# Attention on one core: the reciprocals of the row sums move to the head of VectorE's step

### What does this kernel compute?

```python
scores = jnp.where(local_mask[None, None], scores, -jnp.inf)
attn_local = jnp.einsum('bhqk,bhkd->bhqd', jax.nn.softmax(scores, axis=-1), v)
scores_g = jnp.einsum('bhqd,bhgd->bhqg', q, k_g) * scale
attn_global = jnp.einsum('bhqg,bhgd->bhqd', jax.nn.softmax(scores_g, axis=-1), v_g)
gate = jax.nn.sigmoid(hidden_states @ Wg + bg).reshape(b, 1, t, 1)
out = (1.0 - gate) * attn_local + gate * attn_global
```

### What was edited?

In VectorE's step, `invert` moves from behind the two maxima to the front. No instruction is added, removed or resized, and every wait stays with its instruction.

```diff
             def step(i, s):
+                if exists(i, s):
+                    invert(i, s + 1)
                 if exists(i, s + 8):
                     maxima(i, s + 9)
                     maxima_global(i, s + 9)
-                if exists(i, s):
-                    invert(i, s + 1)
                 if exists(i, s + 8):
                     lower_global(i, s + 9)
                 if exists(i, s):
                     weigh(i, s + 1)
                 if exists(i, s + 4) and by(s + 4) == BY_DVE:
                     low(i, s + 4)
                 if exists(i, s):
                     outputs(i, s + 1)
```

### What did one profiled run look like?

One profiled execution on the slowest core, in us unless ns is written; L12 is line 12 of the kernel. 1 busy time (PEld: TensorE's weight loads), 2 busy tenths in 40 slices (PEclk: granted clock), 3 DMA queues, 4 the chain that ended last, 5 costly groups with the idle time before them and its releaser, 6 DMA issues. The chain is left out here.

```text
span 2880.3 us, 86837 instructions
## 1 busy us (share of the span) xinstructions
PE 2541.6 (88%) x26699; PEld 2160.5 (75%) x26700; DVE 1702.2 (59%) x4722; ACT 1597.8 (55%) x3504; POOL 1697.8 (59%) x1910
## 2 busy tenths in 40 slices
PE   6659999999998994888888888878849999999998
PEld 5438888888887553777777777746637888888887
DVE  7853333333333784999999999958833333333332
ACT  6734333444443563889898898846713433344443
POOL 6754445445454453888888888846735445445554
PEclk9659999999999997999999999989969999999999
DMA  9624444444444796444444444326514444444444
GB/s 260 221 58 74 77 77 73 75 77 76 75 77 72 186 227 135 95 94 93 99 96 98 96 95 101 85 94 205 171 35 76 76 77 76 73 75 77 75 77 70
DMA packets 583168, 291.65 MB, mean 101 GB/s; under 512 B 404360, under 2 KB 560650, under 8 KB 582796
## 3 DMA queue, kind: packets, MB, share of 16 engines
q1 hardware_dynamic: 510656, 208.20, 30.7%
q0 software_dynamic: 60992, 73.45, 16.7%
q10 hardware_dynamic: 11404, 8.66, 1.0%
HBM read 162.84 MB, written 98.97 MB: 91 GB/s over the span
## 5 line engine op out<-in xcount | busy, mean ns | idle before, releaser
L1210 DVE SCALAR_TENSOR_TENSOR ffn_hT<-ffn_psH,ffn_hT 128x512 f16<-128x512 f32 x544 | 375.8, 691 | 886.1 <-ACT ffn_hT L1172 886.1
L1118 PE MATMUL ffn_psH<-ffn_xT,const_w 128*128 128x256 f16 x6528 | 740.1, 274 | 10.4 <-DMA ffn_xT<-ffn_parts 10.4
L1132 PE MATMUL ffn_psY<-const_w,ffn_hT 128*128 x6528 | 737.9, 273 | 8.1 <-DVE ffn_hT L1210 8.0
L1118 PEld LDWEIGHTS ffn_psH<-ffn_xT,const_w 128*128 x6528 | 641.1, 98 | 87.9 <-issue 11.4
L1132 PEld LDWEIGHTS ffn_psY<-const_w,ffn_hT 128*128 128x128 f16 x6528 | 639.5, 98 | 84.3 <-issue 9.5
L1181 ACT ACTIVATE ffn_y<-ffn_psY,ffn_entry 128x256 f32<-128x256 f32 x272 | 114.2, 471 | 651.7 <-PE ffn_psY L1132 638.1
L1172 ACT ACTIVATE ffn_hT<-ffn_psH 128x512 f16<-128x512 f32 x544 | 324.4, 597 | 219.5 <-PE ffn_psH L1118 215.3
L1954 ACT ACTIVATE att_prob<-att_psS,att_shift 128x192 f32<-128x192 f32 x1024 | 347.9, 423 | 82.3 <-DVE att_probG L2018 80.6
L1740 POOL TENSOR_TENSOR att_probT<-att_prob,att_probT 128x512 f16<-128x512 f32 x320 | 371.1, 1160 | 25.6
L422 POOL DMA_INDIRECT scratch_list<-route_entry,route_slot_i x256 | 246.0, 961 | 107.2 <-issue 88.3
L1890 PE MATMUL att_psT<-const_ident,att_prob 128*128 128x128 f32 x1536 | 264.1, 286 | 47.2 <-DVE att_probT L2025 41.5
(11 more groups left out here) (203 smaller groups left out, 4114.1 us busy)
## 6 DMA issues: line engine op xcount, KB each, us to landing
att_k<-scratch_ks SPq DMA_DIRECT2D x192, 96.0 KB
route_w<-in_L_ffn_W SPq DMA_DIRECT2D x16, 1024.0 KB, 7.1
att_v<-scratch_vs SPq DMA_DIRECT2D x32, 408.0 KB, 3.3
scratch_vs<-qkv_vrow SPq DMA_DIRECT2D x16, 544.0 KB, 8.1
att_v<-scratch_vs SPq DMA_DIRECT2D x32, 272.0 KB, 3.8
att_v<-scratch_vs SPq DMA_DIRECT2D x64, 136.0 KB, 3.6
route_x<-in_L_attn_hidden_states SPq DMA_DIRECT2D x16, 512.0 KB, 8.8
scratch_acc<-in_L_attn_hidden_states SPq DMA_DIRECT2D x16, 512.0 KB
```

Source lines behind the costliest of these rows:

```text
L1118: ins = pe.matmul(psH[f2][:, f * SLOTS:(f + 1) * SLOTS], w1[:, wh, k * FFN + col:k * FFN + col + P], xT[b][:, xh, k, :], start=(k == 0 and ...
L1132: ins = pe.matmul(psY[b][:, h * D:(h + 1) * D], hT[b][hh][:, f, h * P:(h + 1) * P], w2[:, wh, f * D:(f + 1) * D], start=(f == 0 and (wh, h ...
L1210: dve.scalar_tensor_tensor(hT[b][1][:, 2 * f2:2 * f2 + 2, :].rearrange("p f n -> p (f n)"), psH[f2][:, :], 0.0, hT[b][0][:, 2 * f2:2 * f2 ...
```

### How long did it take before?

| | before |
|---|---|
| median of three runs | 2879.56 us |
| the profiled execution: its own time, its span | 2882.03 us, 2880.3 us |
| VectorE busy from 1250 to 1840 us (inside the attention) | 572.09 of 590 us |
| ScalarE, TensorE, GpSimd busy in the same stretch | 530.07, 515.41, 491.80 us |
| granted TensorE clock in the same stretch | 1.00 of full speed |
| `maxima` (L2003), calls in the whole kernel and in the stretch | 256 and 200 |
| idle of VectorE before `maxima`, before `lower_global`, before `outputs`, in the stretch | 6.2, 7.3, 4.4 us |

### Faster or slower?

The kernel now needs 1.9% more time.

| | before | after |
|---|---|---|
| median | 2880.1 us | 2934.31 us |
| ratio | | 1.0188 (1.0173 to 1.0203) |
| span of the profiled execution | 2880.3 us | 2932.6 us |
| first to last start of `maxima` | 1132.3 to 1890.5 us | 1129.1 to 1939.5 us |
| `maxima` begun from 1250 to 1840 us | 200 | 187 |

The change makes the kernel 54.2 us slower. The stretch from the first to the last `maxima` grows from 758.2 to 810.4 us, by 52.2 us, and the span grows by 52.3 us: the loss lies in the attention loop, spread over its 256 steps, about 0.21 us in each.

A forecast was written before the change was run, and what follows sets the result against it. VectorE was taken to set the pace in the attention. Its joints going from -0.02 to between -0.01 and 0.00 us add about 0.01 us a step, some 2.5 us over 256 steps: 2882 us, 8 in 10 between 2874 and 2892.

The forecast's parts named there:

- the sum of its joints: VectorE's attention step: three joints worth -0.02 us before, -0.01 to 0.00 after, so a step grows by about 0.01 us.
- the late products: Head of the step: reciprocals need the products 1.2 us sooner; slack expected to stay above zero mostly.
- the larger step: Head of the step: reciprocals follow the outputs with one wait, again overlapping by about 0.07 us.
- the second step: Subtraction directly behind the peak reduction, needing its result at once: a joint of 0.04 us.
- the outputs behind the gate product: Join used to size the subtraction behind the peak reduction: also two waits, the first fresh, 0.04 us.
- the +0.01 of the forecast: VectorE's attention step: the forecast growth of about 0.01 us a step, some 2.5 us over 256 steps.
- The rival: Follow-up theory, no chance given: reciprocals at the head put the maxima back by 0.25 us, and ScalarE and the engines behind.
- the ring of engines: The engines behind ScalarE that wait for one another, put back with it in the follow-up theory; no separate size given.

### Why was the prediction wrong?

It forecast 2882 us and no change; the time was 2934.31 us.

Right: VectorE sets the pace, so that the sum of its joints is the sum of the change; the reciprocals at the head don't wait for the late products (only the 0.03 us joint before each of them); and the maxima start 0.02 to 0.03 us behind the reciprocals (measured 0.03).

Wrong, the larger step: "the reciprocals follow the outputs with one wait, again overlapping by about 0.07". They start 0.03 us after the outputs end, 0.10 us later than forecast. The prediction put an overlap down to the number of waits of an instruction. The runs show that the partitions at which the instructions begin decide. The outputs are two instructions, and the last one began at partition 64; what followed it, the maxima before and the reciprocals after, never overlapped. With only the two halves swapped, so that the last one begins at partition 0, the reciprocals overlapped with the outputs by 0.08 us and the maxima with the reciprocals by 0.08, and the kernel with the reciprocals at the head took 2880.63 us. With the reciprocals written to SBUF from partition 0, so that VectorE's last write there was no longer the upper half, the maxima overlapped with them too (0.12 us from start to start in place of 0.25) although the joint to the outputs stayed. The Trainium skill, VectorE: DVE Perf Modes, section "Two Vector instructions with no wait between them", has it that an instruction starts only when all earlier Vector instructions have finished if one of its inputs begins in another quadrant of 32 partitions than the first input that was last read from the same memory, or its output in another than the last output into the same memory. The trace agrees, in both runs. The two halves also read different columns of PSUM; columns alone don't hold an instruction back, as the peak reduction reads other columns than the maxima, both from partition 0, and overlapped with them by 0.08 us. The trace of the kernel before already showed the late start: in its last steps, which take no maxima, the reciprocals stood right behind the outputs and started 0.03 us after their end:

```profile
1892.99 0.58 DVE L2062 TENSOR_TENSOR att_parts<-att_psO,att_share 64x128 f32<-64x128 f32 x2
1893.60 0.22 DVE L2044 RECIPROCAL att_psO<-att_psO 128x8 f32<-128x8 f32 x1
```

Wrong, the second step: the subtraction directly behind the peak reduction was sized at 0.04 us, by the outputs behind the gate product, and took 0.13. In the unrolled last steps of the kernel after it is 0.04 (peak reduction at 1940.35 for 0.41 us, subtraction at 1940.80), so the bare dependency costs what was forecast. In the loop a register operation, for which the prediction had no term, stands behind the wait for the peaks: it begins 0.04 us after the end of the peak reduction and takes 0.04 to 0.05, and the subtraction starts 0.04 later. With the subtraction's two waits in the other order the register operation came ahead of both, but the wait for the peaks became an instruction of its own, 0.02 us long; the gap was 0.10 us and the kernel took 2926.65 us. In the kernel before, the register operation ran under the reciprocals and cost nothing (from 1605.09 to 1605.13 us, the reciprocals from 1604.96 to 1605.17).

Both together are +0.19 us a step, and with the +0.01 of the forecast 0.20; 256 steps make 51 of the 54 us.

The main cause: on an engine without slack, the move took the reciprocals from a place where they were nearly free to one where they cost 0.25 us a step. Behind the peak reduction they lay in the time that the subtraction waits for the peaks anyway, 0.57 us from start to start with them and 0.54 without. At the head they lie behind an instruction on the upper partitions, where neither they nor the maxima behind them can overlap. The number that shows it: with the lower half of the outputs last, the same move costs 17.2 us (2863.42 to 2880.63) in place of 54.2, so about 37 us hang on the upper half's standing last, ahead of the head of the step, and about 17 are left for the lost hiding place. With the reciprocals between the two reductions, away from both places, the kernel took 2889.68 us. The rival, that the head place delays the maxima and through them ScalarE and the ring of engines behind it, doesn't hold: from 1250 to 1840 us VectorE waited for no other engine, before or after the move, so nothing came back to it from the ring, and the other order of the subtraction's waits gained 7.7 us, which the rival put at nothing.

### What carries over to other kernels?

On a saturated engine, price a reordering by the distance from start to start with and without the instruction: one that stands between a producer and its consumer can be free, and can cost more than its length elsewhere (here 0.25 us for 0.22). It can also cover a register operation that stands between the consumer's waits, as it did here. Before putting an instruction behind another, look at where the same pair already stands in the trace, and at the partitions at which the two begin; for a pair of instructions on the two halves of the partitions, try the order in which the last one begins where what follows begins. In the kernel before, that alone took the time from 2881.34 to 2863.42 us (ratio 0.9941, 0.9925 to 0.9958).

### What did the runs show of the hardware?

A product of 8 elements a partition, 153 to 168 ns over the whole kernel before, took 154 to 1161 ns once its second input also came from SBUF (the reciprocals stored there), and in the timeline it ended when GpSimd's instruction ended: at 1603.9 us with a cast that ran from 1603.27 to 1603.88. The Trainium skill, SBUF — State Buffer, section "SBUF: two separate sides", says that a VectorE instruction with two SBUF inputs and a GpSimd instruction that reads SBUF contend for a shared pair of ports, which whichever starts first holds for the whole instruction while the other waits. The trace agrees: over the stretch from 1250 to 1840 us the mean was 449 ns against 155, and each of the 134 products of 179 that took over 0.17 us ended 0.02 to 0.03 us after a GpSimd instruction did.

The maxima were 0.90 us long behind overlapped reciprocals and 0.94 behind overlapped outputs, against 0.96 behind a gap; no run here tells why.
